# A recommendation tower: second layer in three fp32r passes, third layer with h2 as weights

**Trace summary.** One profiled execution on the slowest core, in us unless ns is written; L12 is line 12 of the kernel. 1 busy time (PEld: TensorE's weight loads), 2 busy tenths in 40 slices (PEclk: granted clock), 3 DMA queues, 4 the chain that ended last, 5 costly groups with the idle time before them and its releaser, 6 DMA issues.

```text
span 627.5 us, 10201 instructions
## 1 busy us (share of the span) xinstructions
PE 405.0 (65%) x4224; PEld 367.5 (59%) x4224; DVE 235.6 (38%) x300; ACT 137.5 (22%) x268; POOL 267.2 (43%) x283
## 2 busy tenths in 40 slices
PE   1774464946289381992829846496545957279967
PEld 1662453936189371992719735395545946279855
DVE  4982161823138050560507404092131813138100
ACT  2330120212023030321312221212302303023422
POOL 6777464173703736045550646307371173700010
PEclk9995585977779786896959958599676987679998
DMA  8964422041211422123221313114131142210120
GB/s 199 217 146 130 164 66 72 17 138 51 73 31 26 138 52 63 31 55 106 64 52 33 124 35 74 42 35 135 42 76 41 21 134 52 70 34 9 29 40 1
DMA packets 47254, 45.74 MB, mean 73 GB/s; under 512 B 35089, under 2 KB 37927, under 8 KB 46314
## 3 DMA queue, kind: packets, MB, share of 16 engines
q1 hardware_dynamic: 35608, 26.10, 16.7%
q0 software_dynamic: 8864, 17.87, 10.8%
q10 hardware_dynamic: 2738, 1.15, 0.7%
HBM read 39.52 MB, written 5.55 MB: 72 GB/s over the span
## 4 chain that ended last, share of the span: by engine, by line
PE 55%; issue 26%; another core or an unknown queue 9%; ACT 4%; DMA 2%; DVE 2%; ACTq 1%; SPq 0%; DVEq 0%
PE work L342 23%; PE gram L371 16%; PE work L354 4%; PE work L411 3%; PE work L396 3%; PE work L398 3%; PE work L397 2%; DMA inter<-in_tbl 2%; DVE onehot L482 2%; ACT embT L451 1%; ACT embT L558 1%; PE work L419 1%; ACTq L251 1%; DVE tab_lo L467 1%
## 5 line engine op out<-in xcount | busy, mean ns | idle before, releaser
L314 POOL DMA_INDIRECT emb<-in_tbl,ids_all x272 | 263.6, 969 | 284.4 <-PE work L354 200.8
L482 DVE TENSOR_TENSOR onehot<-ids_bc,row_idf 125x1024 fp32r<-125x1024 int32 (+2 forms) x232 | 198.0, 921 | 187.1 <-PE work L342 165.8
L371 PE MATMUL gram<-embT 128*54 128x52 f32 x2048 | 104.3, 259 | 171.0 <-issue 142.6
L371 PEld LDWEIGHTS gram<-embT 128*54 128x54 f32 x2048 | 91.0, 175 | 189.2 <-issue 173.9
L342 PE MATMUL work<-onehot,tab_hi 125*128 125x256 f32 x672 | 174.1, 298 | 33.8 <-issue 24.9
L342 PE MATMUL work<-onehot,tab_lo 125*128 125x256 f32 x672 | 168.9, 289 | 1.4 <-issue 1.4
L342 PEld LDWEIGHTS work<-onehot,tab_hi 125*128 125x128 f32 x672 | 132.8, 198 | 39.6 <-issue 26.8
L342 PEld LDWEIGHTS work<-onehot,tab_lo 125*128 125x128 f32 x672 | 133.2, 198 | 3.3 <-issue 3.3
L558 ACT COPY embT<-work 128x512 f32<-128x512 f32 (+1 forms) x41 | 30.2, 792 | 202.5 <-PE work L342 112.0
L507 DVE TENSOR_TENSOR x_lo<-misc,x_hi 128x256 fp32r<-128x256 f32 (+1 forms) x24 | 8.8, 417 | 124.1 <-ACT x_hi L578 115.5
L566 ACT COPY inter<-gram 118x416 f32<-118x416 f32 x64 | 32.3, 507 | 57.5 <-remote 32.1
(11 more groups left out here) (33 smaller groups left out, 147.0 us busy)
## 6 DMA issues: line engine op xcount, KB each, us to landing
ids_bc<-in_sel_ids SPq DMA_DIRECT2D x7, 1280.0 KB
grams<-inter SPq DMA_DIRECT2D x64, 84.5 KB
emb<-in_tbl,ids_all POOLq DMA_INDIRECT x272
inter<-in_tbl SPq DMA_DIRECT2D x3, 448.0 KB
h<-in_tbl SPq DMA_DIRECT2D x3, 448.0 KB
ids_bc<-in_sel_ids SPq DMA_DIRECT2D x4, 256.0 KB, 5.1
misc<-in_bottom SPq DMA_DIRECT2D x8, 128.0 KB
misc<-in_tbl SPq DMA_DIRECT2D x2, 448.0 KB
```

The source lines that it names most:

```text
L314: pool.indirect_dma_start(out=emb[:, t % TILE_SLOTS, f, :], out_offset=None, in_=gather_tables[f], in_offset=bass.IndirectOffsetOnAxis(ap= ...
L371: last = nc.tensor.matmul(gram[side * SIDE:side * SIDE + TWO * NF, n % 2, q, 0:COLS], two.rearrange("d s f -> d (s f)"), two[:, :, 0:NG], ...
L482: nc.vector.tensor_tensor(onehot[0:k, at % RING, 0:width], ids_bc[0:k, four[0]:four[-1] + 1, :].rearrange("p i n -> p (i n)"), row_idf[0:k ...
```

**Old kernel.**

- time, median of 3 runs: 634.59 us (630.1 to 634.71)
- profiled execution: time, span: 629.68 us, 627.5 us
- mean granted TensorE clock: 0.801 of full speed
- PE / PEld busy: 65% / 59%
- VectorE / ScalarE / GpSimd busy: 38% / 22% / 43%
- chain that ended last: PE 55%, issue 26%, unknown queue 9%, ACT 4%
- `mlp1` matmuls (L396 to L398): 384, busy 112.0 us
- `mlp2` matmuls (L411): 128 records for 64 matmuls, busy 29.0 us
- `mlp3` matmuls (L419): 32 records for 16 matmuls, busy 8.4 us

**Task.**

```python
e = jnp.stack([tbl_f[ids[:, f]] for f in range(27)], axis=1)      # 2048 x 27 x 128, fp32
x = einsum('bfd,bgd->bfg', e, e), lower triangle only             # 351 pairs
h = concatenate([bottom, x, bottom], axis=1)                      # 607 columns
h = jnp.maximum(h @ W_top1 + b_top1, 0.0)                         # 512
h = jnp.maximum(h @ W_top2 + b_top2, 0.0)                         # 256
y = h @ W_top3                                                    # 1
```

**Patch.**

- `w_top2` is split into two fp32r parts (`w2_hi`, `w2_lo`), in two loads and on VectorE. ScalarE writes the first layer's output straight to fp32r (`x_hi`), two blocks at a time, and VectorE takes the remainder from the PSUM bank (`split_h1`), which also frees the bank. `mlp2` then has 24 fp32r matmuls a half, where it had 8 in fp32.
- `b_top1` is a row of the first layer's weights, against a row of ones in `packed`.
- `mlp3` has the 128x128 blocks of `h2` as weights and `w3` as the moving column: four matmuls of one column, where it had two of 256. The result lies over 128 partitions, is copied as 128x2 and stored by two DMAs.
- The buffers `h1`, `w2` and `b1` go. The three staging buffers of the tables are now `misc`, `inter` and the second slot of `emb`, in a fixed order that isn't a plain ring, so tile 1's gathers wait for the last table that is staged there. The pair rows of `w_top1` come one 512-column block at a time; the ids of tiles 10 to 15 are loaded later, over the first ones.

The core of the diff:

```diff
-STAGE = 3
+ID_SLOTS = 10
+STAGE_OF = [0, 1, 2, 1, 2, 0, 1, 0, 1, 0]
...
+    ONES = -(-PAIR_ROWS[-1] // QS) * QS
+    X_ROWS = PAIR_ROWS[:-1] + [ONES + 1, D]
...
+        PAIRS_AT, ODD_AT, H1_AT = 2, M1 + 1, [3, 4, 1, 2]
...
+        stage = [misc, inter[:, :, :].rearrange("p c n -> p (c n)"), emb[:, 1, :, :].rearrange("p f d -> p (f d)")]
...
+        W1_ORDER = [2, 0, 1]
+        W1_WIDE = [0, 1, 1]
+        w2_raw = wide[1].rearrange("p (c n) -> p c n", n=H2)
...
-                if n >= STAGE:
-                    sp.wait_ge(table_lo, n - STAGE + 1)
+                ahead = [x for x in range(n) if STAGE_OF[x] == STAGE_OF[n]]
+                if ahead:
+                    sp.wait_ge(table_lo, ahead[-1] + 1)
...
-            sp.wait_ge(w1_split, 1)
-            for c, k in enumerate(PAIR_ROWS):
-                sp.dma_start(w1_raw[c // 2][0:k, c % 2, :], w_top1[D + c * P:D + c * P + k, :]).then_inc(w1_loaded, 16)
+            sp.wait_ge(w1_padded, 1)
+            sp.dma_start(wide[W1_WIDE[2]][ONES:ONES + 1, :], b_top1.rearrange("(o n) -> o n", o=1)).then_inc(w1_loaded[2], 16)
+            for n, c in enumerate(W1_ORDER):
+                if n:
+                    sp.wait_ge(w1_split, n)
+                sp.dma_start(wide[W1_WIDE[c]][0:PAIR_ROWS[c], :], w_top1[D + c * P:D + c * P + PAIR_ROWS[c], :]).then_inc(w1_loaded[c], 16)
+
+            def load_w2(half):
+                sp.wait_ge(w1_split, CH + 1)
+                if half:
+                    sp.wait_ge(w2_split, 1)
+                sp.dma_start(w2_raw, w_top2.rearrange("(c p) n -> p c n", p=P)[:, half * 2:half * 2 + 2, :]).then_inc(w2_loaded, 16)
...
                 load_packs(sp, 2 * h, PACKS, packs_loaded)
+                if h == 0:
+                    load_w2(0)
+                if 2 * h + 2 == TILES - ID_SLOTS:
+
+                    is_filled(sp, "rows", 2 * h + 1, NGR - 1)
+                    sp.dma_start(ids_all[:, 0:2 * h + 2, :], ids_v[:, ID_SLOTS:, :]).then_inc(ids_loaded[2], 16)
...
+                if h == 0:
+                    load_w2(1)
...
+                if t == 1:
+                    pool.wait_ge(table_lo, max(n for n, to in enumerate(STAGE_OF) if to == 2) + 1)
...
             def mlp2(h):
 
                 if h == 0:
-                    pe.wait_ge(weights_loaded, 16 * 4)
+                    pe.wait_ge(weights_loaded, 16 * 2)
+                    pe.wait_ge(w2_split, 2)
                 for m in range(M2):
                     out = take_bank("mlp2", h, m)[:, 0:HALF]
                     for c in range(M1):
                         if m == 0:
                             is_freed(pe, "mlp1", h, c // 2)
-                        last = nc.tensor.matmul(out, w2[:, c, m * P:(m + 1) * P], h1[:, c, :], start=(c == 0), stop=(c == M1 - 1))
+                        cols, at = slice(m * P, (m + 1) * P), H1_AT[c]
+                        nc.tensor.matmul(out, w2_hi[:, c, cols], x_hi[:, at, :], start=(c == 0), stop=False)
+                        nc.tensor.matmul(out, w2_hi[:, c, cols], x_lo[:, at, :], start=False, stop=False)
+                        last = nc.tensor.matmul(out, w2_lo[:, c, cols], x_hi[:, at, :], start=False, stop=(c == M1 - 1))
                     last.then_inc(filled, 1)
...
             def mlp3(h):
 
-                out = take_bank("mlp3", h, 0)[0:1, 0:HALF]
+                out = take_bank("mlp3", h, 0)
                 for c in range(M2):
                     is_freed(pe, "mlp2", h, c)
-                    last = nc.tensor.matmul(out, w3[:, c:c + 1], h2[:, c, :], start=(c == 0), stop=(c == M2 - 1))
+                    for t in range(HALF // P):
+                        last = nc.tensor.matmul(out[:, t:t + 1], h2[:, c, t * P:(t + 1) * P], w3[:, c:c + 1],
+                                                start=(c == 0 and t == 0), stop=(c == M2 - 1), skip_group_check=True)
                 last.then_inc(filled, 1)
...
+            def split_h1(h):
+                for b in range(M1 // 2):
+                    at = H1_AT[2 * b]
+                    dve.wait_ge(h1_hi_ready, h * (M1 // 2) + b + 1)
+                    nc.vector.scalar_tensor_tensor(out=x_lo[:, at:at + 2, :].rearrange("p m n -> p (m n)"), in0=bank("mlp1", h, b), scalar=0.0,
+                                                   in1=x_hi[:, at:at + 2, :].bitcast(F32).rearrange("p m n -> p (m n)"),
+                                                   op0=ALU.max, op1=ALU.subtract).then_inc(freeing("mlp1", h, b), 1)
...
+                    if h == 1 and n == RING:
+                        split_w2(0)
+                    if h > 1 and n == RING:
+                        split_h1(h - 2)
                     one_hot(h, n)
...
+                if h == 0:
+                    for c in W1_ORDER[:2]:
+                        split_w1(c)
+                if h == HALVES - 1:
+                    split_h1(h - 1)
                 for g in range(1, NGR, 2):
                     rows_out(dve, nc.vector.tensor_copy, 2 * h + 1, g)
                 if h == 0:
-                    split_w1()
+                    split_w1(W1_ORDER[2])
+                elif h == 1:
+                    split_w2(1)
             split_packed(HALVES - 1)
+            split_h1(HALVES - 1)
...
             def relu1(h):
-                if h == 0:
-                    act.wait_ge(weights_loaded, 16 * 4)
-                for m in range(M1):
-                    if m % 2 == 0:
-                        is_filled(act, "mlp1", h, m // 2)
-                    last = nc.scalar.activation(h1[:, m, :], bank("mlp1", h, m // 2)[:, m % 2 * HALF:(m % 2 + 1) * HALF], ACT.Relu, bias=b1[:, m:m + 1])
-                    if m % 2:
-                        last.then_inc(freeing("mlp1", h, m // 2), 1)
+                for b in range(M1 // 2):
+                    at = H1_AT[2 * b]
+                    is_filled(act, "mlp1", h, b)
+                    nc.scalar.activation(x_hi[:, at:at + 2, :].rearrange("p m n -> p (m n)"), bank("mlp1", h, b), ACT.Relu).then_inc(h1_hi_ready, 1)
...
-                nc.scalar.copy(y[:, :], bank("mlp3", h, 0)[0:1, 0:HALF]).then_inc(freeing("mlp3", h, 0), 1)
+                    act.wait_ge(y_stored, 32 * h)
+                nc.scalar.copy(y[:, :], bank("mlp3", h, 0)[:, 0:HALF // P]).then_inc(freeing("mlp3", h, 0), 1)
                 is_freed(act, "mlp3", h, 0)
-                act.dma_start(out_v[h], y[:, :].rearrange("o (t s b) -> o t s b", t=2, s=QUADS)).then_inc(y_stored, 16)
+                with nc.allow_non_contiguous_dma(reason="one number of each partition"):
+                    for t in range(HALF // P):
+                        act.dma_start(out_v[h, t], y[:, t:t + 1]).then_inc(y_stored, 16)
```

More of the change, by code:

```diff
@@ L50, in dlrm_tower @@
     X_ORDER = [CH] + list(reversed(range(CH)))
-    X_ROWS = PAIR_ROWS + [D]
+    ONES = -(-PAIR_ROWS[-1] // QS) * QS
+    X_ROWS = PAIR_ROWS[:-1] + [ONES + 1, D]
     PACKS = []
@@ L148, in dlrm_tower @@
     bottom_v = bottom.rearrange("(m b p) d -> m p b d", b=HALF // P, p=P)
-    out_v = out.rearrange("(m s t b) one -> m t s (b one)", s=QUADS, t=2, b=QS)
+    out_v = out.rearrange("(m s t b) one -> m t s b one", s=QUADS, t=2, b=QS)
     grams = nc.dram_tensor("grams", [TILES, QUADS, NF, NG, QS], F32, kind="Internal").ap()
@@ L160, in dlrm_tower @@
         row_id = sb("row_id", [P, sum(ROW_IDS)], I32)
-        ids_all = sb("ids_all", [P, TILES, NGA], I32)
+        ids_all = sb("ids_all", [P, ID_SLOTS, NGA], I32)
         ids_bc = sb("ids_bc", [P, NSEL, HALF], I32)
@@ L168, in dlrm_tower @@
         inter = sb("inter", [P, COLS, QS])
-        misc = sb("misc", [P, (CH + 2) * HALF])
-        x_hi = sb("x_hi", [P, CH + 2, HALF], F32R)
-        x_lo = sb("x_lo", [P, CH + 2, HALF], F32R)
+        misc = sb("misc", [P, (CH + 1) * HALF])
+        x_hi = sb("x_hi", [P, M1 + 2, HALF], F32R)
+        x_lo = sb("x_lo", [P, M1 + 2, HALF], F32R)
         w1_hi = sb("w1_hi", [P, CH + 1, H1], F32R)
         w1_lo = sb("w1_lo", [P, CH + 1, H1], F32R)
[L174 to L178, removed]
+        w2_hi = sb("w2_hi", [P, M1, H2], F32R)
+        w2_lo = sb("w2_lo", [P, M1, H2], F32R)
+        small = sb("small", [P, 2 * M2 + HALF // P])
+        w3, b2, y = small[:, 0:M2], small[:, M2:2 * M2], small[:, 2 * M2:]
         h2 = sb("h2", [P, M2, HALF])
@@ L181, in dlrm_tower @@
         bot = misc[:, CH * HALF:(CH + 1) * HALF].rearrange("p (b d) -> p b d", d=D)
[L182 to L191, removed]
+        PAIRS_AT, ODD_AT, H1_AT = 2, M1 + 1, [3, 4, 1, 2]
+        stage = [misc, inter[:, :, :].rearrange("p c n -> p (c n)"), emb[:, 1, :, :].rearrange("p f d -> p (f d)")]
+        assert max(CHUNKS) * D <= min(COLS * QS, NGA * D) and D * (HALF // P) == HALF and CH == 3 and len(TABLE_ORDER) == len(STAGE_OF)
+        assert all(CHUNKS[i] * D <= (CH + 1) * HALF for n, i in enumerate(TABLE_ORDER) if STAGE_OF[n] == 0)
+        wide = [packed[:, 0:2, :].rearrange("p c n -> p (c n)"), h2[:, :, :].rearrange("p m n -> p (m n)")]
+        W1_ORDER = [2, 0, 1]
+        W1_WIDE = [0, 1, 1]
```

(115 more changed lines are left out.)

**After the run.** New time over old: 1.0183, so slower.

| | before | after |
|---|---|---|
| time, median | 634.52 us (630.1 to 638.55, 10 runs) | 645.29 us (643.76 to 647.83, 10 runs) |
| ratio to before, 95% interval | | 1.0183 (1.0146 to 1.022): slower by 1.8% |
| profiled execution: time, span | 629.68, 627.5 us | 644.94, 643.1 us |
| PE / VectorE / ScalarE / GpSimd busy | 405.0 / 235.6 / 137.5 / 267.2 us | 397.0 / 248.7 / 132.9 / 265.8 us |
| mean granted TensorE clock | 0.801 | 0.789 |

The profiled execution of before was one of its fast ones, so the two spans differ by 15.6 us where the medians differ by 10.8.

The account below looks back on a forecast made before the run. TensorE was taken to carry the chain, with only work outside gather stretches counting. Terms of -1.4, -3, +1.4, +0.4 and +1 to +3 us were summed to about -1 to -2 on 634.59, so 633 us, range 624 to 643.

Parts of the forecast that it names:

- two stores for one at the end, +0.4 us: At the kernel's end, the result goes out in two stores where it had one: 0.4 us given back.
- The sum itself: Whole kernel: all gains and losses together make about -1 to -2 us on 634.59, so 633 us.
- The third layer's gain, -3 us: `mlp3`, on the path every half: 0.95 us becomes about 0.5 with eight short passes; seven times 0.45 is -3 us.
- The second layer: `mlp2`: 24 fp32r matmuls take 2.9 us, 0.7 less; only two in the last half count, -1.4 us.
- The remainder: Last two halves, between layers one and two: VectorE's new remainder adds some 0.7 us each time, +1.4 us.
- The start's mechanism: Kernel start: tile 1's gathers wait for the fifth table's split; with staging buffers freed later, +1 to +3 us.
- The strongest way to slower that was named: Fifth table comes several microseconds later, shifting GpSimd's gathers, and `mlp2` starves in gather stretches: 643 us; slower had chance 0.20.

**Why the prediction was wrong.**

The change took the kernel from 634.5 to 645.3 us (ratio 1.0183, 1.0146 to 1.022), outside the range of 624 to 643 us around a forecast of 633. The cause is the store of the result. With h2 as weights the result lies over 128 partitions, and each half stores it as 256 pieces of 4 bytes; with the old third layer and its one-row store put back, all else as changed, the kernel took 635.0 us, a ratio of 1.0025 to the kernel before (0.9992 to 1.0059), and the new third layer and store alone, on the kernel before, made it 14.3 us slower.

- **The step that failed: "two stores for one at the end, +0.4 us".** It fits the issue of one more store, and has nothing for a later completion. The issue did grow by some 0.5 us (1.13 us for the two, 0.60 us for the one before), but the end came 9.6 us after the last store's issue, where it came 2.0 us after: +7.5 us where +0.4 was forecast. All other terms together came to -2 to 0 us.
- **The sum itself was added up too low.** Its terms, -1.4, -3, +1.4, +0.4 and +1 to +3 us, make -1.6 to +0.4 us, not -1 to -2. That is small beside the miss.
- **What the sum left out altogether: the earlier halves' result stores delay other stores.** In the last half the pair products of tile 14 are stored at 590.30 us on SyncE's queue, and the result of half 5 follows 0.6 us later on ScalarE's. The read-back of the products waits for their store, and started 7.7 us after its issue rather than 4.2. With the first seven results not stored at all the wait was 3.1 us, and the kernel took 638.39 us (which also spares the 1.13 us in which half 6's result is issued at the end). In the halves with gathers the same delay is there (387.73 - 380.08 = 7.7 us from store to read-back in one of them, where before it was 4.0) but costs nothing that shows: 75.0 and 75.2 us pass from half to half after the change (380.08, 455.06, 530.23 us for the even tile's store), 75.2 and 75.0 before (377.28, 452.44, 527.47 us).
- **The third layer's gain, -3 us, wasn't there on the path.** Eight one-column passes were guessed at 0.5 us; they took 1.00 us, and the two 256-column matmuls before 0.95. The trace has a weight load of 128x128 with each of the eight; that these set the pace is argued, not shown. That the kernel with the new third layer but a row stored came out at 631.64 us, 3.4 us under the one with the old third layer and store on the same chip, isn't explained: nothing on the third layer's own stretch accounts for it (0.98 us there), and the result's copy, the store or scatter weren't parted.
- **The second layer was sized right where it counts.** In the last half 24 fp32r matmuls take 2.89 us (2.9 was forecast), 0.6 us less than the 3.47 us of before, and the last MLP's 3.12 us where it was 3.69: -1.2 us for the two on the path, where -1.4 was forecast. In the halves with gathers they took 3.0 to 4.6 us, with gaps that the profile puts down to issue, against 3.62 us before; that is neither gain nor loss, as TensorE idles behind them (5.55 us in the half looked at). It idles until ScalarE has filled embT, not freed it, as the prediction has it.
- **The remainder cost less than forecast:** 1.31 us from layer one to layer two where 0.85 was, +0.46 us instead of +0.7. It is on the chain once, at the end, and not twice: in the half before the last the chain runs over the late store and the read-back.
- **The start's mechanism was right, its size isn't settled.** Tile 1's gathers wait for the fifth table's split and began at 27.90 us instead of 26.84 (1 to 3 us later was forecast), and the first table splits weren't later. But by the store of tile 2's products the changed kernel's profiled execution was 4.4 us behind (155.89 us against 151.45). Three kernels with the same start, but another store or fewer of them, were 0.9, 3.2 and 4.7 us behind there, so scatter has a part in it. With the old third layer and store put back, which has this start too, nothing of it showed in the time.
- **The strongest way to slower that was named,** gathers shifted by late staging and a starving TensorE, gave 643 us, near the measured time by luck: the second layer's gaps are there but lie in idle time, and the kernel with the old third layer and store put back has the same start and second layer and took 635.0 us.

What in the store's form costs it is narrowed down, not settled. As many 4-byte pieces, each 512 bytes from the next in a scratch, gave a ratio of 1.0021 (0.9985 to 1.0058) to the kernel before, and as many pieces of 512 bytes 0.9992 (0.9964 to 1.002). So neither the size nor the number of the pieces costs the time by itself; the slow store has pieces that are small and also lie side by side. With the distance, though, those runs changed how a store is divided: 288 packets follow its last issue in either, 264 where the pieces lie side by side, 32 and 8 beside the 256 pieces. Whether the distance or this division makes the difference, and whether another tensor than the output has a part in it, no run here parts. The Trainium skill, "DMA: Bandwidth & Descriptors", under Specifications, puts line rate at transfers of 512 bytes or more, with read-modify-write below that. By that rule alone the pieces that lie apart should be as slow as those side by side; in the runs the end came 2.4 us after the last issue with the pieces apart, and 9.6 us with them side by side.

**What to carry to other kernels.**

Price a store by the pieces that it makes and when it completes, not by its issue: a result turned from a row to a column makes single numbers of it, side by side in DRAM, and here that cost 7.5 us at the end, more than the whole second layer of a half takes (2.89 us). Look at what follows a store on other queues, too: a store that is off the path in most of the kernel may hold up one that is on it near the end. And where a kernel ends with the wait for its last store, as here, that completion is on the path; read it as the span's end less the last issue.

**What the runs showed of the hardware.**

The late completion isn't time in which data moves. The DMA activity of the changed kernel from 633.5 us to the end, in 40 slices of 0.24 us (busy share in tenths), and its packets:

```profile
DMA  0000020110000000000000000000000000000000
...
DMA packets 264, 0.00 MB, mean 0 GB/s; under 512 B 264, under 2 KB 264, under 8 KB 264
```

The last packet is over by 635.7 us, and the program ends at 643.1: 7.4 us without a packet. The Trainium skill, "DMA: Bandwidth & Descriptors", under "Anatomy of one DMA — SWDGE (gpsimd) path", says that a semaphore fires only when the last byte is confirmed in the target memory, and that this can take surprisingly long where that is HBM. The trace agrees in kind (these DMAs are issued by ScalarE, though): the wait lies behind the packets. Nor did the pair products' packets run longer: the same view from 590 to 601 us

```profile
DMA  0002777468320000000000000000000029011100
```

(slices of 0.275 us) shows them over by 593.3 us, while SyncE is released at 598.0 us. With a row of numbers stored instead, on the changed kernel, the read-back came 3.1 us after the products' store was issued, with the pieces 512 bytes apart 3.3 us, with the pieces side by side on the kernel before 13.8 us (602.66 - 588.89). So here writes of one queue completed late because of another queue's pieces. What happens in the memory in that time, no run here shows.
